# Halving the chunks between the column tiles in every block of a dropout, matrix product and layer norm

## The chip, the core and the metric

The kernel runs on one core of a Trainium2 chip. Its time is the device time of one execution in microseconds (us); lower is better. The kernel before was timed three times. The change keeps the inputs, the output and the arithmetic in float32.

Five engines work on the core, each through its own list of instructions: TensorE (PE in the profile; its weight loads are the row PEld), VectorE (DVE), ScalarE (ACT), GpSimd (POOL) and SyncE (SP). They meet at semaphores. Sixteen DMA engines move data between the device memory and the on-chip memory; SyncE and ScalarE each have a queue of DMAs.

## The reference

`x` is 8192 x 64, `adj` is 8192 x 8192 (its zeros are multiplied like all else), `u` is 8192 x 64.

```python
keep = (u >= 0.1).astype(x.dtype)
x_drop = x * keep / (1.0 - 0.1)
y = x + jnp.matmul(adj, x_drop)
m = jnp.mean(y, axis=-1, keepdims=True)
v = jnp.var(y, axis=-1, keepdims=True)
return (y - m) / jnp.sqrt(v + 1e-5)
```

`adj` has 268 MB, and each element is needed once.

## The kernel before

The 8192 rows of the output are 64 groups of 128 rows, and the 8192 terms of each sum are 64 chunks of 128. The host lays `adj` out anew so that each load reads one long stretch per partition.

*Multiplying.* The dropped x of a chunk (128 x 64) is the stationary operand; a stretch of `adj` (128 x up to 512 columns, a column being a row of the output) streams past it. As the stationary operand has only 64 columns, the array is split into two column tiles: tile 0 writes partitions 0 to 63 of the sums, tile 1 writes 64 to 127. In the full blocks and in NEXT both tiles have the same chunk and different output rows (`multiply`, L139 to L146): a block is 2 x 512 = 1024 rows. In the last group both tiles have the same 128 output rows and different chunks, q and 32 + q, a *pair* (`multiply_final`, L148 to L155); the two halves are added by a product with `join`, two unit matrices of 64 on top of one another (L195).

*Blocks.* There are seven full blocks of 8 groups, then NEXT (7 groups, 448 columns per tile), then the final group alone. A full block comes in 8 pieces of 8 chunks, 4 MB each, into 4 slots of `raw`; SyncE loads a slot again as soon as `multiplied` says that the piece in it is done (L116 to L119). NEXT has nine loads (L121 to L127), the final group six, of 10, 8, 6, 4, 2 and 2 pairs (L130 to L132), all into slot 0 and issued once that slot is free.

*After a block.* ScalarE copies the sums from `acc` to `sums` (L205). TensorE turns them, so that output rows lie on partitions: four products with `eye` (L157 to L161), and for NEXT three of these and two halves (L163 to L170). TensorE waits for the copy before the turn and goes on to the next block behind it. VectorE adds x (L235), takes mean and variance (L239, L243), GpSimd raises to the power -0.5 (L287), VectorE scales (L252), and ScalarE waits for that and stores the block from its own queue (L207 to L210).

*The end.* TensorE multiplies the first final piece, then turns NEXT and puts x of the final group into `final_turned` (L188 to L190), then multiplies the other five pieces. ScalarE's list at the end is: copy NEXT's sums, wait for NEXT's rows and store them, wait for the final products, copy them (L215 to L218). Then come the product with `join`, VectorE's and GpSimd's steps for one group and SyncE's store of 32 KB (L133, L134).

What sets the order is this list on each engine, written out by hand, and the semaphores.

Of the kernel before, what the change touches and what calls it, by code (L numbers as in the profile page):

```python
# [6 lines left out]
D = 64  # L7
CHUNKS = N // P
TILES = 2
DMA = 16  # L10


WIDTH = 512
GROUP = 8
BLOCKS = 7
PER_PIECE = 8
PIECES = CHUNKS // PER_PIECE
SLOTS = 4
ROUNDS = PIECES // SLOTS
# [3 lines left out]
NEXT_WIDTH = 448  # L23
NEXT_GROUP = 7
NEXT = [(0, 0, 8), (1, 8, 16), (2, 16, 24), (3, 24, 32), (0, 32, 40), (1, 40, 48), (2, 48, 55), (3, 55, 60),
        (3, 60, 64)]
NEXT_ROUND = [s for s, _, _ in NEXT].index(0, 1)


PAIRS = CHUNKS // TILES  # L30
FINAL = [(0, 10), (10, 18), (18, 24), (24, 28), (28, 30), (30, 32)]
# [5 lines left out]
def dropout_matmul_layernorm(nc, x, u, adj, adj_next, adj_final, out):  # L37
# [7 lines left out]
    with ExitStack() as ctx:  # L45
        def sbuf(name, shape):
            return ctx.enter_context(nc.sbuf_tensor(name, shape, fp32))
# [4 lines left out]
        def semaphore(name):  # L52
            return ctx.enter_context(nc.semaphore(name))
# [8 lines left out]
        rows = sbuf("rows", [P, GROUP, D])  # L62
        stats = sbuf("stats", [P, GROUP, 6])
        moments = sbuf("moments", [P, GROUP, 2])
        var_eps = sbuf("var_eps", [P, GROUP])
        minus_half = sbuf("minus_half", [P, GROUP])
        rstd = sbuf("rstd", [P, GROUP])
        normed = sbuf("normed", [P, GROUP, D])
# [8 lines left out]
        turned = psum("turned", [P, GROUP, D])  # L77
# [20 lines left out]
        final_done = semaphore("final_done")  # L98
# [6 lines left out]
        out_stored = semaphore("out_stored")  # L105
        final_stored = semaphore("final_stored")

        block = ctx.enter_context(nc.Block())

        @block.sync  # L110
        def _(sp):
            sp.dma_start(dropped[:, :, :], u_dram).then_inc(u_loaded, DMA)  # L112
            sp.dma_start(x_sb[:, :, :], x_dram).then_inc(x_loaded, DMA)  # L113
            for s in range(SLOTS):
                sp.dma_start(raw[:, s, :], adj[s]).then_inc(raw_loaded[s], DMA)  # L115
            with sp.Fori(1, BLOCKS * ROUNDS) as g:  # L116
                for s in range(SLOTS):
                    sp.wait_ge(multiplied, (g - 1) * SLOTS + s + 1)
                    sp.dma_start(raw[:, s, :], adj[g * SLOTS + s]).then_inc(raw_loaded[s], DMA)  # L119
            chunk = TILES * NEXT_WIDTH  # L120
            for n, (s, c0, c1) in enumerate(NEXT):  # L121

                first_in_slot = c0 if s != SLOTS - 1 or n < NEXT_ROUND else NEXT[-2][1]
                at = (c0 - first_in_slot) * chunk
                sp.wait_ge(multiplied, BLOCKS * PIECES - SLOTS + min(n, len(NEXT) - 2) + 1)
                sp.dma_start(raw[:, s, at:at + (c1 - c0) * chunk],
                             adj_next[:, c0 * chunk:c1 * chunk]).then_inc(next_loaded[n], DMA)  # L127

            sp.wait_ge(multiplied, BLOCKS * PIECES + NEXT_ROUND + 1)
            for n, (q0, q1) in enumerate(FINAL):  # L130
                sp.dma_start(raw[:, 0, q0 * TILES * P:q1 * TILES * P],
                             adj_final[:, q0 * TILES * P:q1 * TILES * P]).then_inc(final_loaded[n], DMA)  # L132
            sp.wait_ge(normed_ready, BLOCKS + 2)  # L133
            sp.dma_start(out_dram[:, (CHUNKS - 1) * D:], final_normed[:, :]).then_inc(final_stored, DMA)  # L134
            sp.wait_ge(final_stored, DMA)

        @block.tensor
        def _(pe):
            def multiply(s, at, c0, c1, width):  # L139
                for c in range(c0, c1):  # L140
                    for t in range(TILES):
                        start = at + ((c - c0) * TILES + t) * width
                        last = nc.tensor.matmul(acc[t * D:(t + 1) * D, 0:width], dropped[:, c, :],  # L143
                                                raw[:, s, start:start + width],
                                                start=(c == 0), stop=(c == CHUNKS - 1))
                return last  # L146

            def multiply_final(q0, q1):  # L148
                for q in range(q0, q1):
                    for t in range(TILES):  # L150
                        start = (q * TILES + t) * P
                        last = nc.tensor.matmul(final_acc[t * D:(t + 1) * D, 0:P], dropped[:, t * PAIRS + q, :],  # L152
                                                raw[:, 0, start:start + P],
                                                start=(q == 0), stop=(q == PAIRS - 1))
                return last  # L155

            def turn(groups):  # L157
                for i in range(groups // TILES):
                    last = nc.tensor.matmul(turned[:, i * TILES:(i + 1) * TILES, :], sums[:, i * P:(i + 1) * P],  # L159
                                            eye[:, :], start=True, stop=True)  # L160
                return last  # L161

            def turn_next():  # L163
                turn(NEXT_GROUP)

                for t in range(TILES):
                    last = nc.tensor.matmul(turned[t * D:(t + 1) * D, NEXT_GROUP - 1, :],
                                            sums[:, NEXT_WIDTH - D:NEXT_WIDTH], eye[:, t * D:(t + 1) * D],
                                            start=True, stop=True)
                return last  # L170

            pe.wait_ge(x_dropped, 1)
            pe.wait_ge(eye_ready, 1)
            pe.wait_ge(join_ready, 1)
            with pe.Fori(0, BLOCKS) as b:
                for i in range(PIECES):
                    pe.wait_ge(raw_loaded[i % SLOTS], (b * ROUNDS + i // SLOTS + 1) * DMA)
                    multiply(i % SLOTS, 0, i * PER_PIECE, (i + 1) * PER_PIECE, WIDTH).then_inc(multiplied, 1)
                pe.wait_ge(sums_ready, b + 1)
                turn(GROUP).then_inc(block_turned, 1)  # L180
            for n, (s, c0, c1) in enumerate(NEXT):
                pe.wait_ge(next_loaded[n], DMA)
                at = (c0 - NEXT[-2][1]) * TILES * NEXT_WIDTH if n == len(NEXT) - 1 else 0
                multiply(s, at, c0, c1, NEXT_WIDTH).then_inc(multiplied, 1)
            for n, (q0, q1) in enumerate(FINAL):
                if n == 1:
                    pe.wait_ge(sums_ready, BLOCKS + 1)
                    turn_next().then_inc(block_turned, 1)  # L188

                    nc.tensor.matmul(final_turned[:, 0:D], eye[:, :], x_sb[:, CHUNKS - 1, :], start=True, stop=False)  # L190
                pe.wait_ge(final_loaded[n], DMA)
                last = multiply_final(q0, q1)
            last.then_inc(final_multiplied, 1)
            pe.wait_ge(final_sums_ready, 1)
            nc.tensor.matmul(final_turned[:, 0:D], final_sums[:, :], join[:, :],  # L195
                             start=False, stop=True).then_inc(final_done, 1)

        @block.scalar
        def _(act):
# [7 lines left out]
            def store(b, groups):  # L207
                act.wait_ge(normed_ready, b + 1)
                act.dma_start(out_dram[:, b * GROUP * D:(b * GROUP + groups) * D],
                              normed[:, 0:groups, :]).then_inc(out_stored, DMA)  # L210

            for b in range(BLOCKS):
                take_sums(b, (b + 1) * PIECES, WIDTH)
                store(b, GROUP)
            take_sums(BLOCKS, BLOCKS * PIECES + len(NEXT), NEXT_WIDTH)  # L215
            store(BLOCKS, NEXT_GROUP)
            act.wait_ge(final_multiplied, 1)
            nc.scalar.copy(final_sums[:, :], final_acc[:, 0:P]).then_inc(final_sums_ready, 1)  # L218
            act.wait_ge(out_stored, (BLOCKS + 1) * DMA)

        @block.vector
        def _(dve):
# [8 lines left out]
            def normalise(b, groups):  # L231
                if b:
# [3 lines left out]
                                        x_sb[:, b * GROUP:b * GROUP + groups, :], ALU.add).then_inc(rows_ready, 1)  # L236
# [12 lines left out]
                if b:  # L249
                    dve.wait_ge(out_stored, b * DMA)  # L250
                for i in range(groups):
                    last = nc.vector.tensor_scalar(normed[:, i, :], rows[:, i, :], moments[:, i, 0:1],  # L252
                                                   rstd[:, i:i + 1], ALU.subtract, ALU.mult)
                last.then_inc(normed_ready, 1)

            for b in range(BLOCKS):
                normalise(b, GROUP)
            normalise(BLOCKS, NEXT_GROUP)

            dve.wait_ge(final_done, 1)  # L260
# [10 lines left out]
        def _(pool):  # L271
# [12 lines left out]
            for b in range(BLOCKS + 1):  # L284
                groups = GROUP if b < BLOCKS else NEXT_GROUP
# [39 lines left out]
```

## Time and profile before

| | us |
|---|---|
| median of three runs (lowest to highest) | 650.37 (650.14 to 650.54) |
| the profiled execution | 650.56 |
| its span, first to last instruction | 648.7 |
| TensorE busy, of the span | 503.8 |
| VectorE / ScalarE / GpSimd busy | 43.1 / 6.2 / 14.8 |
| share of 16 DMA engines' span that the load queue's packets take | 97.9% |

Busy times of engines overlap and don't add up. In the profile a float32 product counts as two MATMUL records, so the 128 records at L152 are 64 products of the final group. Lines such as L143 are lines of the kernel before. A time in brackets at the end of a timeline row is how long the engine stood idle before it, and behind the arrow is what released it. The granted clock (PEclk) is given as a share of 2.4 GHz; 0.50 is 1.2 GHz.

### The profile page before, as it was taken

How to read it: one execution, taken by the hardware profiler on the slowest of the kernel's cores; microseconds unless marked ns; L12 is line 12 of the kernel's file. 1: busy time of each engine (PE TensorE's matmuls, PEld its weight loads, DVE VectorE, ACT ScalarE, POOL GpSimd, SP SyncE). 2: the span in 40 equal slices, each digit the busy share in tenths (PEclk: the TensorE clock that was granted, in tenths of full speed). 3: DMA queues.
4: the chain of work that ended last, by engine and by line, in shares of the span. 5: the costliest groups of instructions: out<-in, count | busy, mean ns of one | idle time of the engine just before them, and what ended most of it. 6: DMA issues, size and time to landing. Idle time of an engine off the chain costs nothing.

```text
span 648.7 us, 5089 instructions
## 1 busy us (share of the span) xinstructions
PE 503.8 (78%) x2246; PEld 165.9 (26%) x2246; DVE 43.1 (7%) x211; ACT 6.2 (1%) x10; POOL 14.8 (2%) x19
## 2 busy tenths in 40 slices
PE   0586887777976878887886977888777878787797
PEld 0122222222221222222221322322222222232235
DVE  3100002000020000100011000200002000020003
ACT  0000000000000000000000000000000000000000
POOL 0000001000010000100000000100001000010001
PEclk9989989989999899978899888978899888998999
DMA  9999999999999999999999999999999999999994
GB/s 368 440 421 440 430 421 440 431 434 424 440 432 430 426 436 432 429 430 432 434 426 434 428 438 428 432 428 438 430 430 434 432 430 426 435 431 428 430 419 188
DMA packets 11815, 274.83 MB, mean 424 GB/s; under 512 B 1440, under 2 KB 1568, under 8 KB 2976
## 3 DMA queue, kind: packets, MB, share of 16 engines
q1 hardware_dynamic: 10656, 272.67, 97.9%
q10 hardware_dynamic: 1152, 2.06, 0.8%
q8 instruction: 5, 0.08, 0.0%
q14 instruction: 2, 0.02, 0.0%
HBM read 272.63 MB, written 2.10 MB: 424 GB/s over the span
## 4 chain that ended last, share of the span: by engine, by line
DMA 76%; PE 21%; issue 1%; SPq 1%; DVE 0%; POOL 0%; POOLq 0%; DVEq 0%
DMA raw<-adj_dram 68%; PE acc L143 21%; DMA raw<-adj_next_dram 9%; PE final_acc L152 0%; POOL rstd L287 0%; SPq L115 0%; DVE stats L239 0%; SPq L119 0%; PE turned L159 0%; DVE rows L235 0%; POOLq L45 0%; DVE moments L243 0%; SPq L113 0%; SPq L112 0%; DVE final_normed L267 0%
## 5 line engine op out<-in xcount | busy, mean ns | idle before, releaser
L143 PE MATMUL acc<-raw,dropped 128*64 128x512 f32 (+1 forms) x2048 | 486.6, 632 | 135.3 <-DMA raw<-adj_dram 124.5
L143 PEld LDWEIGHTS acc<-raw,dropped 128*64 128x64 f32 x2048 | 150.6, 146 | 465.6 <-issue 281.0
L235 DVE TENSOR_TENSOR rows<-turned,x_sb 128x512 f32<-128x512 f32 (+1 forms) x8 | 5.5, 683 | 575.7 <-PE turned L159 515.2
L287 POOL TENSOR_TENSOR rstd<-var_eps,minus_half 128x8 f32<-128x8 f32 (+1 forms) x8 | 13.0, 1623 | 627.1 <-DVE var_eps L246 627.1
L252 DVE TENSOR_SCALAR normed<-rows,moments,rstd 128x64 f32<-128x64 f32 x63 | 14.8, 308 | 14.0 <-POOL rstd L287 14.0
L159 PE MATMUL turned<-eye,sums 128*128 128x128 f32 x62 | 9.0, 288 | 4.8 <-ACT sums L205 4.8
L205 ACT COPY sums<-acc 128x512 f32<-128x512 f32 (+1 forms) x8 | 4.6, 579 | 628.7 <-PE acc L143 628.7
L159 PEld LDWEIGHTS turned<-eye,sums 128*128 128x128 f32 x62 | 7.5, 191 | 11.1 <-ACT sums L205 11.0
L239 DVE BATCH_NORM_STATS2 stats<-rows 128x6 f32<-128x64 f32 x63 | 8.8, 212 | 0.3
L152 PE MATMUL final_acc<-raw,dropped 128*64 128x128 f32 x128 | 7.4, 274 | 0.0
L152 PEld LDWEIGHTS final_acc<-raw,dropped 128*64 128x64 f32 x128 | 6.9, 137 | 0.7 <-DMA raw<-adj_final_dram 0.6
L243 DVE BATCH_NORM_AGGREGATE moments<-stats 128x2 f32<-128x6 f32 x63 | 5.1, 152 | 0.3
L228 DVE TENSOR_TENSOR dropped<-dropped,x_sb 128x4096 f32<-128x4096 f32 x1 | 4.4, 4424 | 2.7 <-DMA x_sb<-x_dram 2.7
L224 DVE TENSOR_SCALAR dropped<-dropped 128x4096 f32<-128x4096 f32 x1 | 2.3, 2293 | 8.6 <-DMA dropped<-u_dram 8.6
L195 PE MATMUL final_turned<-join,final_sums 128*128 128x64 f32 x2 | 0.4, 299 | 1.2 <-ACT final_sums L218 1.2
L246 DVE TENSOR_SCALAR var_eps<-moments 128x8 f32<-128x8 f32 (+1 forms) x8 | 1.4, 171 | 0.3
L205 ACT ACT_TABLE_LOAD x1 | 1.3, 1283 | 0.7 <-PEq L318 0.7
L195 PEld LDWEIGHTS final_turned<-join,final_sums 128*128 128x128 f32 x2 | 0.3, 188 | 1.5 <-ACT final_sums L218 1.5
L290 POOL TENSOR_TENSOR final_rstd<-final_var,minus_half 128x1 f32<-128x1 f32 x1 | 0.6, 550 | 3.6 <-DVE final_var L265 3.6
L190 PE MATMUL final_turned<-x_sb,eye 128*128 128x64 f32 x2 | 0.4, 299 | 0.0
L267 DVE TENSOR_SCALAR final_normed<-final_turned,final_moments,final_rstd 128x64 f32<-128x64 f32 x1 | 0.3, 344 | 0.7 <-POOL final_rstd L290 0.7
L218 ACT COPY final_sums<-final_acc 128x128 f32<-128x128 f32 x1 | 0.3, 267 | 9.1 <-DVE normed L252 9.1
(16 smaller groups left out, 3.0 us busy)
## 6 DMA issues: line engine op xcount, KB each, us to landing
raw<-adj_dram SPq DMA_DIRECT2D x56, 4096.0 KB, 31.5
raw<-adj_next_dram SPq DMA_DIRECT2D x6, 3584.0 KB, 28.3
raw<-adj_next_dram SPq DMA_DIRECT2D x1, 3136.0 KB, 25.3
raw<-adj_next_dram SPq DMA_DIRECT2D x1, 2240.0 KB, 23.5
dropped<-u_dram SPq DMA_DIRECT2D x1, 2048.0 KB, 7.8
x_sb<-x_dram SPq DMA_DIRECT2D x1, 2048.0 KB, 12.3
out_dram<-normed ACTq DMA_DIRECT2D x7, 256.0 KB, 14.1
raw<-adj_next_dram SPq DMA_DIRECT2D x1, 1792.0 KB, 27.4
```

What stands on the lines that cost most here:

```text
L143: last = nc.tensor.matmul(acc[t * D:(t + 1) * D, 0:width], dropped[:, c, :], raw[:, s, start:start + width], start=(c == 0), stop=(c == CH ...
L152: last = nc.tensor.matmul(final_acc[t * D:(t + 1) * D, 0:P], dropped[:, t * PAIRS + q, :], raw[:, 0, start:start + P], start=(q == 0), sto ...
L159: last = nc.tensor.matmul(turned[:, i * TILES:(i + 1) * TILES, :], sums[:, i * P:(i + 1) * P], eye[:, :], start=True, stop=True)
L205: nc.scalar.copy(sums[:, 0:width], acc[:, 0:width]).then_inc(sums_ready, 1)
L224: nc.vector.tensor_scalar(dropped[:, :, :], dropped[:, :, :], P_DROP, 1.0 / (1.0 - P_DROP), ALU.is_ge, ALU.mult).then_inc(drop_scaled, 1)
L228: nc.vector.tensor_tensor(dropped[:, :, :], dropped[:, :, :], x_sb[:, :, :], ALU.mult).then_inc(x_dropped, 1)
L235: nc.vector.tensor_tensor(rows[:, 0:groups, :], turned[:, 0:groups, :], x_sb[:, b * GROUP:b * GROUP + groups, :], ALU.add).then_inc(rows_r ...
L239: last = nc.vector.bn_stats(stats[:, i, :], rows[:, i, :])
L243: last = nc.vector.bn_aggr(moments[:, i, :], stats[:, i, :])
L246: nc.vector.tensor_scalar(var_eps[:, 0:groups], moments[:, 0:groups, 1], EPS, None, ALU.add).then_inc(var_ready, 1)
L252: last = nc.vector.tensor_scalar(normed[:, i, :], rows[:, i, :], moments[:, i, 0:1], rstd[:, i:i + 1], ALU.subtract, ALU.mult)
L287: nc.gpsimd.tensor_tensor(rstd[:, 0:groups], var_eps[:, 0:groups], minus_half[:, 0:groups], ALU.pow).then_inc(rstd_ready, 1)
```

## The change

All blocks are now multiplied as the final group was: both column tiles have the same output rows and the two chunks of a pair. A full block therefore has 512 rows (4 groups) and 32 pairs, in 4 pieces of 8 pairs, still 4 MB each. There are 15 such blocks, then NEXT with 384 rows (3 groups) in five loads of 10, 8, 6, 5 and 3 pairs, then the final group of 128 rows in seven loads of 8, 8, 6, 4, 3, 2 and 1 pairs. Every turn is a product with `join` (64 columns) instead of `eye` (128 columns), one per group.

ScalarE stores two blocks at a time, after every second block, from a `normed` with room for both. SyncE stores the last full block and NEXT together, and then the final group. The product that puts x of the final group into `final_turned` is moved ahead of the loop over the blocks.

```diff
-WIDTH = 512
-GROUP = 8
-BLOCKS = 7
-PER_PIECE = 8
+WIDTH = 512
+GROUPS = WIDTH // P
+BLOCKS = 15
+PER_PIECE = PAIRS // SLOTS
...
-NEXT = [(0, 0, 8), (1, 8, 16), (2, 16, 24), (3, 24, 32), (0, 32, 40), (1, 40, 48), (2, 48, 55), (3, 55, 60),
-        (3, 60, 64)]
+NEXT_WIDTH = 384
+NEXT = [(0, 0, 0, 10), (1, 10, 10, 18), (2, 18, 18, 24), (3, 24, 24, 29), (2, 23, 29, 32)]
...
-FINAL = [(0, 10), (10, 18), (18, 24), (24, 28), (28, 30), (30, 32)]
+FINAL = [(0, 8), (8, 16), (16, 22), (22, 26), (26, 29), (29, 31), (31, 32)]
...
+            sp.wait_ge(normed_ready, BLOCKS + 1)
+            stored = (BLOCKS - 1) * GROUPS
+            sp.dma_start(out_groups(stored, GROUPS + NEXT_GROUPS),
+                         normed[:, 0:GROUPS + NEXT_GROUPS, :]).then_inc(next_stored, DMA)
             sp.wait_ge(normed_ready, BLOCKS + 2)
...
+            def multiply(sum_bank, width, s, q_slot, q0, q1):
                 for q in range(q0, q1):
                     for t in range(TILES):
+                        start = ((q - q_slot) * TILES + t) * width
+                        last = nc.tensor.matmul(sum_bank[t * D:(t + 1) * D, 0:width], dropped[:, t * PAIRS + q, :],
+                                                raw[:, s, start:start + width],
+                                                start=(q == 0), stop=(q == PAIRS - 1))
...
+                for i in range(groups):
+                    last = nc.tensor.matmul(turned[:, i, :], sums[:, i * P:(i + 1) * P], join[:, :],
                                             start=True, stop=True)
...
+            nc.tensor.matmul(final_turned[:, 0:D], eye[:, :], x_sb[:, CHUNKS - 1, :], start=True, stop=False)
             with pe.Fori(0, BLOCKS) as b:
...
                 if n == 1:
                     pe.wait_ge(sums_ready, BLOCKS + 1)
-                    turn_next().then_inc(block_turned, 1)
-
-                    nc.tensor.matmul(final_turned[:, 0:D], eye[:, :], x_sb[:, CHUNKS - 1, :], start=True, stop=False)
+                    turn(NEXT_GROUPS)
...
             for b in range(BLOCKS):
+                take_sums(b, (b + 1) * SLOTS, WIDTH)
+                if b % STORED == STORED - 1:
+                    act.wait_ge(normed_ready, b + 1)
+                    act.dma_start(out_groups((b + 1 - STORED) * GROUPS, STORE_GROUPS),
+                                  normed[:, :, :]).then_inc(out_stored, DMA)
+            take_sums(BLOCKS, BLOCKS * SLOTS + len(NEXT), NEXT_WIDTH)
             act.wait_ge(final_multiplied, 1)
...
-                if b:
-                    dve.wait_ge(out_stored, b * DMA)
+                if b >= STORED:
+                    dve.wait_ge(out_stored, b // STORED * DMA)
```

## Rows read from the trace of the kernel before

**Rows 1.** The page: clock and bytes by slice, load queue, chain by engine.

```profile
PEclk9989989989999899978899888978899888998999
...
GB/s 368 440 421 440 430 421 440 431 434 424 440 432 430 426 436 432 429 430 432 434 426 434 428 438 428 432 428 438 430 430 434 432 430 426 435 431 428 430 419 188
...
q1 hardware_dynamic: 10656, 272.67, 97.9%
...
DMA 76%; PE 21%; issue 1%; SPq 1%; DVE 0%; POOL 0%; POOLq 0%; DVEq 0%
```

**Rows 2.** Timeline of TensorE at one block boundary: start us, us, instruction, idle before.

```profile
92.48 7.09 PE L143 MATMUL acc<-raw,dropped 128*64 128x512 f32 x32 [0.92 <-DMA raw<-adj_dram]
100.25 1.16 PE L159 MATMUL turned<-eye,sums 128*128 128x128 f32 x8 [0.69 <-ACT sums L205]
102.19 7.09 PE L143 MATMUL acc<-raw,dropped 128*64 128x512 f32 x32 [0.79 <-DMA raw<-adj_dram]
```

**Rows 3.** Chain of waits near its end: start us, us, what.

```profile
631.52 3.23 PE acc L143 x16
```

**Rows 4.** Timeline of all engines at the end.

```profile
597.41 6.23 PE L143 MATMUL acc<-raw,dropped 128*64 128x448 f32 x32 [0.90 <-DMA raw<-adj_next_dram]
...
634.61 2.40 PE L152 MATMUL final_acc<-raw,dropped 128*64 128x128 f32 x40
634.79 0.53 ACT L205 COPY sums<-acc 128x448 f32<-128x448 f32 x1 [64.71 <-PE acc L143]
...
636.94 0.94 PE L159 MATMUL turned<-eye,sums 128*128 128x128 f32 x6
...
637.81 0.34 PE L167 MATMUL turned<-eye,sums 128*64 128x64 f32 x4
...
638.07 0.43 PE L190 MATMUL final_turned<-x_sb,eye 128*128 128x64 f32 x2
...
638.44 5.02 PE L152 MATMUL final_acc<-raw,dropped 128*64 128x128 f32 x88
...
642.32 1.65 DVE L252 TENSOR_SCALAR normed<-rows,moments,rstd 128x64 f32<-128x64 f32 x7 [1.60 <-POOL rstd L287]
644.00 0.34 ACTq L209 DMA_DIRECT2D out_dram<-normed  x1
644.38 0.27 ACT L218 COPY final_sums<-final_acc 128x128 f32<-128x128 f32 x1 [9.05 <-DVE normed L252]
```

**Rows 5.** DMA view, issues by size: KB each, median us to landing.

```profile
raw<-adj_final_dram SPq DMA_DIRECT2D x1, 1280.0 KB, 22.4
...
raw<-adj_final_dram SPq DMA_DIRECT2D x1, 512.0 KB, 26.7
raw<-adj_final_dram SPq DMA_DIRECT2D x2, 256.0 KB, 26.9
```

**Rows 6.** The final loads' line: issue ns min/median/max, first and last start us.

```profile
L131 SPq DMA_DIRECT2D raw<-adj_final_dram x6: 328/432/433, 612.2 to 614.5; - x6
```

**Rows 7.** A stretch of 0.5 us: busy by engine; last PEclk, DMA share, GB/s.

```profile
640.50:641.00 0.50, 0.50 (x14) 0.50 (x10) 0.19 (x2) 0.00 (x0) 0.20 (x1) 1.00 0.08 29
```

**Rows 8.** Timeline of TensorE: a piece and two joined pieces at reduced clock.

```profile
82.77 8.78 PE L143 MATMUL acc<-raw,dropped 128*64 128x512 f32 x32 [2.63 <-DMA raw<-adj_dram]
...
278.85 16.80 PE L143 MATMUL acc<-raw,dropped 128*64 128x512 f32 x64 [3.10 <-DMA raw<-adj_dram]
```

**Rows 9.** Timeline of ScalarE at the first block: the store's issue.

```profile
107.92 0.38 ACTq L209 DMA_DIRECT2D out_dram<-normed  x1
```

**Rows 10.** The tile normed: its stores' time to landing.

```profile
DMA to landing us min/median/max: 1.9/14.1/14.5
```

**Rows 11.** Timeline at the start: TensorE's first piece.

```profile
23.24 7.17 PE L143 MATMUL acc<-raw,dropped 128*64 128x512 f32 x20 [23.24 <-DMA raw<-adj_dram]
```

**Rows 12.** Stretches of 1 us at the ends of one fall of the clock.

```profile
277.00:278.00 1.00, 0.00 (x0) 0.00 (x0) 0.00 (x0) 0.00 (x0) 0.00 (x0) 0.90 1.08 463
284.00:285.00 1.00, 1.00 (x6) 0.37 (x4) 0.00 (x0) 0.00 (x0) 0.00 (x0) 0.68 0.76 328
```

More of the change, by code:

```diff
@@ L115, in _ @@
                 sp.dma_start(raw[:, s, :], adj[s]).then_inc(raw_loaded[s], DMA)
-            with sp.Fori(1, BLOCKS * ROUNDS) as g:
+            with sp.Fori(1, BLOCKS) as b:
                 for s in range(SLOTS):
[L118 to L127, printed above, removed]
@@ new lines, in _ @@
+            for n, (s, q_slot, q0, q1) in enumerate(NEXT):
+                sp.wait_ge(multiplied, (BLOCKS - 1) * SLOTS + s + 1)
+                sp.dma_start(raw[:, s, (q0 - q_slot) * pair:(q1 - q_slot) * pair],
+                             adj_next[:, q0 * pair:q1 * pair]).then_inc(next_loaded[n], DMA)
+            sp.wait_ge(multiplied, BLOCKS * SLOTS + 1)
+            pair = TILES * P
+            for n, (q0, q1) in enumerate(FINAL):
+                sp.dma_start(raw[:, 0, q0 * pair:q1 * pair],
+                             adj_final[:, q0 * pair:q1 * pair]).then_inc(final_loaded[n], DMA)
@@ L135, in _ @@
+            sp.wait_ge(next_stored, DMA)
             sp.wait_ge(final_stored, DMA)
@@ L157, in turn @@
             def turn(groups):
[L158 to L168, printed above, removed]
+                for i in range(groups):
+                    last = nc.tensor.matmul(turned[:, i, :], sums[:, i * P:(i + 1) * P], join[:, :],
                                             start=True, stop=True)
-                return last
+                last.then_inc(block_turned, 1)
             pe.wait_ge(x_dropped, 1)
@@ L205, in take_sums @@
                 nc.scalar.copy(sums[:, 0:width], acc[:, 0:width]).then_inc(sums_ready, 1)
[L207 to L210, printed above, removed]
             for b in range(BLOCKS):
[L213 to L216, printed above, removed]
+                take_sums(b, (b + 1) * SLOTS, WIDTH)
[4 more added lines that the diff above has]
+            take_sums(BLOCKS, BLOCKS * SLOTS + len(NEXT), NEXT_WIDTH)
             act.wait_ge(final_multiplied, 1)
             nc.scalar.copy(final_sums[:, :], final_acc[:, 0:P]).then_inc(final_sums_ready, 1)
-            act.wait_ge(out_stored, (BLOCKS + 1) * DMA)
+            act.wait_ge(out_stored, BLOCKS // STORED * DMA)
         @block.vector
@@ L284, in _ @@
             for b in range(BLOCKS + 1):
[L285 removed]
+                groups = GROUPS if b < BLOCKS else NEXT_GROUPS
                 pool.wait_ge(var_ready, b + 1)
```

98 lines of the change are left out of this document (42 added, 56 removed).

## The prediction

> **What bounds the kernel now.** I read the page first: the slices and the queue line. The load queue's packets fill 97.9% of the 16 engines' span, and every slice but the first and the last moves 419 to 440 GB/s [rows 1]. The chain of waits says the same, DMA 76% of it. So the body is bound by reading 272 MB, which the change doesn't shorten, and TensorE only follows: in the timeline of one block boundary a piece of 512 columns takes 7.09 us, the next one arrives 9.71 us later (92.48 to 102.19), and even after the copy's wait (0.69) and the turn (1.16) TensorE stands 0.79 us before it [rows 2]. What can move is the end, where no load is left to hide behind. There I went through the timeline of the last 50 us line by line, then asked the DMA issues when each late load landed.
>
> The last full-width loads end when TensorE starts the last NEXT piece, 631.52 [rows 3]. Issue times and times to landing give the six final loads: the first at 612.2 + 22.4 = 634.6 (TensorE starts on it at 634.61), the last at 614.5 + 26.9 = 641.4 [rows 4 to 6]. In the half microsecond 640.5 to 641 the engines are only 8% busy [rows 7]. Call the last landing E = 641.4. One pair of chunks (128 KB) costs (641.4 - 631.5) / 32 = 0.31 us there. But TensorE multiplies the last 88 records (22 pairs) from 638.44 without a pause and ends at 643.46, 2.1 us after E: it is behind because ten pairs in the first final piece, the turn of NEXT and the product with x stood before them. Then ScalarE does not copy until 644.38: until 643.97 it waits for the rows of block 7 (VectorE's 642.32 + 1.65), then issues their store (0.34) [rows 4]. So the end has two losses behind the loads, 2.1 us of TensorE and 0.9 us of ScalarE's queue. From the start of that copy to the span's end, 648.7, it is 4.3 us.
>
> **The change part by part.**
>
> *Body.* 15 blocks of 4 pieces carry the same bytes as before in pieces of the same 4 MB (60 instead of 56, NEXT shrinks from 29.4 to 12.6 MB). Matmuls per MB are the same: two of 512 columns per 512 KB. Each boundary costs TensorE the 0.69 + 1.16 us of rows 2 (four turns stay four; with 64 columns instead of 128 they cost at most that), now every 4 pieces: 4 x 7.09 + 1.95 = 30.3 us against 4 x 9.71 = 38.8 us of loads; with half clock in every piece (8.78 us, [rows 8]) it would still be 37.1. I take 0; if the cover went, 8 boundaries x 1.95 = 15.6 us is the upper end, but this needs loads faster by a fifth. VectorE and GpSimd have 38.8 us for half the groups whose chain takes 107.92 - 101.41 = 6.5 us from the end of the turn to the store [rows 2, 9]: 0. Stores: seven of 256 KB on ScalarE's queue, as now in the stream; each lands 14 us after its issue [rows 10], and its half of `normed` is wanted again a block later: 0. SP's loop issues a load per freed slot as before; with four slots three loads of 9.71 us stand ahead of it when its predecessor lands, and after the multiplication (7.09 to 8.78) some 20 us of them are left, so a release 1.95 us later changes nothing: 0. ScalarE now waits for the rows only after odd blocks; queued behind is the copy of the next block, some 30 us later: 0. The product of x with eye goes ahead of the loop, while TensorE waits for the first piece (it starts at 23.24, released by that load and not by x [rows 11]): 0 at the front, and 0.37 us less at the end (638.07 to 638.44).
>
> *Loads at the end.* Same bytes, so E stays 641.4 and NEXT ends at 631.5. The seven final loads have 128 packets each, one per partition: one more load of 128 packets over 16 engines, with rows down to 1 KB. The two loads of 2 KB rows, issued 0.46 us apart, landed at 640.9 and 641.4 (614.0 and 614.5 + 26.9) [rows 5, 6]; I take 0.0 for the added one, 0.5 us (about one such spacing) as the upper end, nothing below 0. The Trainium skill speaks against it: "DMA: Bandwidth & Descriptors", section "Rules for kernel authors", wants 1 MiB or more per DMA and its "Anatomy" counts some 2 us of fixed time for each. By that price, paid for each in sequence, the added load would cost 2.0 us and the result would be 650.3, an estimate from that page; this trace disagrees, since the loads of 512, 256 and 256 KB, issued 0.46 us apart, land 0.5 to 0.7 us apart.
>
> SP issues the final loads after NEXT piece 0 is multiplied. That piece, 10 of 32 pairs, lands 22 x 3 x 0.31 = 20.5 us before 631.5, at 611.0; with a late boundary it is done by 619, the issues by 622.3: 9 us before its predecessors have landed. Cost 0.
>
> *TensorE at the end, by the new order.* 448 columns: 32 records in 6.23 us [rows 4], so a pair of chunks (4 records) of 384 columns takes 0.78 x 384 / 448 = 0.67 us, and its load 3 x 0.31 = 0.93. Piece 3 (5 pairs) lands 3 pairs before the end, 628.7, and takes till 632.05. Piece 4 (3 pairs) has landed, till 634.05. Copy (0.53 at 448 columns, taken whole): 634.7. Final piece 0 (8 pairs) lands at 631.5 + 2.5 = 634.0; a final pair takes 5.02 / 22 = 0.228 us, so till 635.9. Three turns: the three of before took 636.94 to 637.81, 0.87; with half the columns between 0.43 and 0.87. I take 0.87, because the weights loaded are the same 128 columns: till 636.75. The other 24 pairs take 5.47 us: 642.2. Their landings (636.5, 638.3, 639.6, 640.5, 641.1, 641.4) are each 0.2 to 0.8 us before TensorE needs them, so it runs through. Bounds: 641.4 + one pair 0.23 + drain = 641.7 if the turns cost half, 642.5 if each of the six waits costs 0.05.
>
> *ScalarE.* With the store on SP the copy follows at once: 642.27 instead of 644.38. What is late next is VectorE: its chain for NEXT took 638.2 to 643.97 = 5.8 us for 7 groups; for 3 it can't be longer, so at worst 636.75 + 5.8 = 642.5, when the copy of the final sums (642.27 + 0.27) ends and their last product is still to come. By groups it is some 3 us, till 640.
>
> *SyncE's store.* 224 KB behind the final loads on the same queue, issued at about 640, 0.34 us. Behind in order it adds 0 to E; interleaved, 1.9 us to landing [rows 10] less the end's latency, 0.6 us. I take 0, because the loads landed in the order of their issue. Queued behind it on SP is only the final store, which comes after VectorE's last steps, when SP is long free.
>
> **Sum.** Copy starts at 642.27: 644.38 - 642.27 = 2.1 us less, with 4.3 us behind it unchanged. Span 648.7 - 2.1 = 646.6; the profiled execution is 650.56, that is 1.86 outside its span: 648.45. The median, 650.37, lies 0.19 below the profiled execution, so 648.3.
>
> **Rivals.**
> 1. *The clock falls in the last stretch.* Since from 628.7 to 642.2 TensorE has no slack in my account, 1 us at 1.2 GHz instead of 2.4 there costs 0.5 us. A usual fall costs a piece 8.78 - 7.09 = 1.7 us [rows 2, 8]: 648.3 + 1.7 = 650.0. For it: the slices' clock row is below full in most slices [rows 1]. Against: the two in the rows come with pauses of 2.63 and 3.10 us [rows 8], and none follows the 0.9 us ones of rows 2; in my schedule the pauses between 611 and 642 are under 1 us, and before shows the clock at 1.00 in the last stretch, where TensorE ran on without such a pause [rows 7]. ("TensorE: Matmul & The Clock Gate", "HAM oscillation", in the Trainium skill puts the fall down to waits for DMA between bursts, which agrees; the forecast doesn't rest on it.)
> 2. *The other side: a long fall.* The clock was at half for nearly 7 us at 277.9 to 284.6 [rows 12], a loss of 3.4. In the same place it gives 648.3 + 3.4 = 651.7, slower. It decides from 4.2 us at half clock within these 13.5.
> 3. *Loads alone end it.* Turns at 0.43 and no waits: copy at 641.75, 647.8.
> 4. *The finer loads do nothing.* The waits between seven small pieces and 0.5 us for the added load eat TensorE's part, the last product ends at 643.46 as now, and only ScalarE's 0.9 us is gained: 649.5.
>
> **How the numbers follow.** Forecast 0.62 (its own range 647.8 to 648.9: the bounds of TensorE's end, the 0.5 us of the added load, and the 0.4 us over which the runs of before spread), rival 3 0.12, rival 1 0.12, rival 4 0.08, rival 2 0.06. The range from 647.4 to 650.0 holds the first three and rival 4; it leaves out rival 2 and part of rival 1. What this kernel's measurement can tell from no change is 0.2%, 1.3 us: faster means below 649.1. Forecast and rival 3 are faster with a little of 1 and 4: 0.76; the same 0.18; slower 0.06.
>
> **What would show it.** In the trace of after: the loads' last landing at 641.4 and the rate of the body unchanged; the final products running through from about 636.8 to 642.2, clock 1.00; ScalarE's copy within 0.1 us of their end; SP's 224 KB store at about 640 and landing before the last store is issued. I am wrong if the body's loads end elsewhere than at 641.4 by over 0.5 us, if a TensorE pause stands between the final pieces, or if the next thing behind the copy grows.

## The result, and the profile after

The changed kernel takes 648.27 us in the median of seven runs (647.96 to 648.88), the kernel before 650.31: 2.0 us less, ratio 0.9968, 95% interval 0.9958 to 0.9977. The forecast was 648.3. The profiled execution, 648.88 with a span of 647.0, is the slowest of the seven.

The page of the kernel after, load queue, beside [rows 1]:

```profile
q1 hardware_dynamic: 10944, 272.90, 98.2%
```

The body is as it was: the same 272 MB, the load queue 98.2% full. What moved is the end. Timeline of all engines of the kernel after (start us, us, instruction, idle before), beside [rows 4]; L152 carries both the blocks and the final group here, L160 is the turn:

```profile
602.59 8.78 PE L152 MATMUL acc<-raw,dropped 128*64 128x512 f32 x32 [2.62 <-DMA raw<-adj_dram]
...
612.05 1.10 PE L160 MATMUL turned<-join,sums 128*128 128x64 f32 x8 [0.69 <-ACT sums L197]
...
613.09 15.70 PE L152 MATMUL acc<-raw,dropped 128*64 128x384 f32 x96
...
629.10 5.38 PE L152 MATMUL acc<-raw,dropped 128*64 128x384 f32 x32 [0.31 <-DMA raw<-adj_next_dram]
...
634.36 1.97 PE L152 MATMUL final_acc<-raw,dropped 128*64 128x128 f32 x32
...
636.26 0.88 PE L160 MATMUL turned<-join,sums 128*128 128x64 f32 x6
...
637.07 5.46 PE L152 MATMUL final_acc<-raw,dropped 128*64 128x128 f32 x96
...
640.43 0.34 SPq L139 DMA_DIRECT2D out_dram<-normed  x1
642.58 0.27 ACT L207 COPY final_sums<-final_acc 128x128 f32<-128x128 f32 x1 [7.57 <-PE final_acc L152]
```

TensorE starts the final group at 634.36, turns NEXT from 636.26 to 637.07 and runs through the last 24 pairs until 642.53. ScalarE copies 0.05 us later, 1.8 us earlier than in [rows 4]. From the start of the copy to the end of the span it is 647.0 - 642.58 = 4.4 us, before 4.3. SyncE's store of the last full block and NEXT goes out at 640.43.

DMA issues of the kernel after by size, beside [rows 5] (its last final load, KB and us to landing), and the line that issues all seven, beside [rows 6] (issue times in ns, first and last start, then the shortest, median and longest time to landing):

```profile
raw<-adj_final_dram SPq DMA_DIRECT2D x1, 128.0 KB, 19.3
```

```profile
L134 SPq DMA_DIRECT2D raw<-adj_final_dram x7: 328/432/2252, 619.8 to 622.5; - x7
...
DMA to landing us min/median/max: 14.5/18.8/19.5
```

The first final load, the one with the shortest time, lands at 619.8 + 14.5 = 634.3, the last at 622.5 + 19.3 = 641.8: 0.4 later than before, in the longest of the seven runs. In a second profile of the same kernel, below, it is 641.5.

### The profile page after: what moved, and what is told of

Read it like the earlier page. It is cut to its first block, busy times and chain, and to the rows that moved or that the text cites. A ratio compares the mean times of both kernels' runs of the same rounds, so it can differ in the third digit from the quotient of the medians.

```text
span 647.0 us, 5290 instructions
## 1 busy us (share of the span) xinstructions
PE 507.6 (78%) x2306; PEld 172.8 (27%) x2306; DVE 48.2 (7%) x227; ACT 10.8 (2%) x18; POOL 17.8 (3%) x27
## 3 DMA queue, kind: packets, MB, share of 16 engines
q1 hardware_dynamic: 10944, 272.90, 98.2%
## 4 chain that ended last, share of the span: by engine, by line
DMA 76%; PE 22%; issue 1%; SPq 0%; another core or an unknown queue 0%; DVE 0%; POOL 0%; POOLq 0%; DVEq 0%
DMA raw<-adj_dram 73%; PE acc L152 21%; DMA raw<-adj_next_dram 3%; PE final_acc L152 0%; SPq L120 0%; SPq L124 0%; POOL rstd L276 0%; PE turned L160 0%; POOLq L46 0%; DVE stats L228 0%; SPq L118 0%; SPq L117 0%; DVE rows L224 0%; DVE final_normed L256 0%
## 5 line engine op out<-in xcount | busy, mean ns | idle before, releaser
L152 PE MATMUL acc<-raw,dropped 128*64 128x512 f32 (+1 forms) x2048 | 482.6, 627 | 107.0 <-DMA raw<-adj_dram 106.6
L152 PEld LDWEIGHTS acc<-raw,dropped 128*64 128x64 f32 x2048 | 149.8, 145 | 427.4 <-issue 278.1
L224 DVE TENSOR_TENSOR rows<-turned,x_sb 128x256 f32<-128x256 f32 (+1 forms) x16 | 6.7, 421 | 562.3 <-PE turned L160 562.3
L276 POOL TENSOR_TENSOR rstd<-var_eps,minus_half 128x4 f32<-128x4 f32 (+1 forms) x16 | 16.0, 1000 | 621.4 <-DVE var_eps L235 621.4
L160 PE MATMUL turned<-join,sums 128*128 128x64 f32 x126 | 17.5, 281 | 10.3 <-ACT sums L197 10.3
L160 PEld LDWEIGHTS turned<-join,sums 128*128 128x128 f32 x126 | 15.3, 191 | 23.7 <-ACT sums L197 23.5
L197 ACT COPY sums<-acc 128x512 f32<-128x512 f32 (+1 forms) x16 | 9.3, 580 | 623.7 <-PE acc L152 623.7
L152 PE MATMUL final_acc<-raw,dropped 128*64 128x128 f32 x128 | 7.4, 274 | 0.0
L152 PEld LDWEIGHTS final_acc<-raw,dropped 128*64 128x64 f32 x128 | 6.9, 137 | 0.6 <-DMA raw<-adj_final_dram 0.5
L235 DVE TENSOR_SCALAR var_eps<-moments 128x4 f32<-128x4 f32 (+1 forms) x16 | 2.7, 170 | 0.5
## 6 DMA issues: line engine op xcount, KB each, us to landing
raw<-adj_next_dram SPq DMA_DIRECT2D x1, 3072.0 KB, 27.4
raw<-adj_next_dram SPq DMA_DIRECT2D x1, 2304.0 KB, 24.5
```

The costliest lines, as they stand in the source:

```text
L152: last = nc.tensor.matmul(sum_bank[t * D:(t + 1) * D, 0:width], dropped[:, t * PAIRS + q, :], raw[:, s, start:start + width], start=(q == ...
L160: last = nc.tensor.matmul(turned[:, i, :], sums[:, i * P:(i + 1) * P], join[:, :], start=True, stop=True)
L197: nc.scalar.copy(sums[:, 0:width], acc[:, 0:width]).then_inc(sums_ready, 1)
L224: nc.vector.tensor_tensor(rows[:, 0:groups, :], turned[:, 0:groups, :], x_sb[:, b * GROUPS:b * GROUPS + groups, :], ALU.add).then_inc(rows ...
L235: nc.vector.tensor_scalar(var_eps[:, 0:groups], moments[:, 0:groups, 1], EPS, None, ALU.add).then_inc(var_ready, 1)
L276: nc.gpsimd.tensor_tensor(rstd[:, 0:groups], var_eps[:, 0:groups], minus_half[:, 0:groups], ALU.pow).then_inc(rstd_ready, 1)
```

## The experiments

All times are medians of 5 to 12 runs, with the ratio to the kernel before or its 95% interval behind them; the kernel before, measured beside each, is 650.35 to 650.44.

### The kernel before: what each part brings there

**e1_sp_store.** NEXT's rows are stored by SyncE instead of ScalarE.

```diff
+            sp.wait_ge(normed_ready, BLOCKS + 1)
+            sp.dma_start(out_dram[:, BLOCKS * GROUP * D:(BLOCKS * GROUP + NEXT_GROUP) * D],
+                         normed[:, 0:NEXT_GROUP, :]).then_inc(next_stored, DMA)
...
-            store(BLOCKS, NEXT_GROUP)
```

> The kernel before with one edit: SyncE, not ScalarE, stores the rows of NEXT. Theory A (ScalarE's list held the copy of the final sums by 0.9 us, as the prediction had it): the copy starts at 643.5 instead of 644.38, the time is 649.4. Theory B (that wait hid another one as long, VectorE being busy with NEXT's rows until 643.97): the copy starts early but VectorE's last steps don't move, 650.0 to 650.3.

Measured: 649.51, ratio 0.9987 [0.9978, 0.9996]. Timeline of the end:

```profile
638.15 5.03 PE L157 MATMUL final_acc<-raw,dropped 128*64 128x128 f32 x88
...
642.03 1.65 DVE L256 TENSOR_SCALAR normed<-rows,moments,rstd 128x64 f32<-128x64 f32 x7 [1.60 <-POOL rstd L291]
643.22 0.27 ACT L222 COPY final_sums<-final_acc 128x128 f32<-128x128 f32 x1 [8.18 <-PE final_acc L157]
```

The copy starts at 643.22, within 0.1 us of the last product and before VectorE has scaled NEXT's rows (643.68). Theory A holds: ScalarE's list had held the copy, 0.84 us.

**e7_x_early.** The product of x with eye stands ahead of the loop, nothing else.

```diff
+            nc.tensor.matmul(final_turned[:, 0:D], eye[:, :], x_sb[:, CHUNKS - 1, :], start=True, stop=False)
             with pe.Fori(0, BLOCKS) as b:
...
-                    nc.tensor.matmul(final_turned[:, 0:D], eye[:, :], x_sb[:, CHUNKS - 1, :], start=True, stop=False)
```

> The kernel before with one edit: the product of x with eye stands ahead of the loop. Theory A (while ScalarE stores NEXT's rows ahead of its copy, that store alone sets the copy at 644.4, and TensorE's end, 0.3 to 0.5 us earlier, is hidden): 650.3, no change, the copy still behind the store. Theory B (the parts of the sum add up whatever their order): 0.34 us earlier, 650.0, as the same edit brought between the two runs with SyncE's store (649.51 and 649.17).

Measured: 650.27, ratio 0.9998 [0.9989, 1.0007]. Timeline of the end:

```profile
631.18 3.23 PE L143 MATMUL acc<-raw,dropped 128*64 128x448 f32 x16 [0.33 <-DMA raw<-adj_next_dram]
...
637.63 4.98 PE L152 MATMUL final_acc<-raw,dropped 128*64 128x128 f32 x88
...
643.65 0.34 ACTq L209 DMA_DIRECT2D out_dram<-normed  x1
644.03 0.27 ACT L218 COPY final_sums<-final_acc 128x128 f32<-128x128 f32 x1 [9.05 <-DVE normed L252]
```

TensorE is done at 642.61, and the copy waits until 644.03 for ScalarE's own store. From the start of NEXT's last piece to the copy it is 12.85 us, before it is 644.38 - 631.52 = 12.86: the gain of TensorE is wholly hidden. Theory A.

**e8_sp_store_x_early.** Both edits.

> The kernel before with two edits: SyncE stores the rows of NEXT, and the product of x with eye stands ahead of the loop. Beside the first edit alone (649.5 measured): Theory A (TensorE bounds the copy there, and the product costs what it cost behind the turn in the kernel after, 0.2 us): 649.2 to 649.3, since VectorE, busy with NEXT's rows until 643.7, stops it there. Theory B (it costs the 0.37 us between 638.07 and 638.44 that the prediction took): 649.1.

Measured: 649.17 [0.9972, 0.9989], so the second edit is worth 0.34 us as soon as the first one has laid it bare. The start of VectorE's final statistics:

```profile
643.81 0.22 DVE L265 BATCH_NORM_STATS2 final_stats<-final_turned 128x6 f32<-128x64 f32 x1
```

The copy starts at 642.93, and now VectorE is the next in line: its final statistics start at 643.81, when NEXT's seven groups are done (642.25 + 1.65 = 643.90, the records overlap a little), with no wait for TensorE left. The time lies between the two theories' figures and doesn't decide between them; the trace has both in it.

**e10_e8_fine_final.** e8 with the seven final loads of the kernel after.

```diff
-FINAL = [(0, 10), (10, 18), (18, 24), (24, 28), (28, 30), (30, 32)]
+FINAL = [(0, 8), (8, 16), (16, 22), (22, 26), (26, 29), (29, 31), (31, 32)]
```

> The kernel before with SyncE's store of NEXT, the product of x ahead of the loop, and the seven final loads of the kernel after (8, 8, 6, 4, 3, 2, 1 pairs). Without the last edit 649.17 was measured. Theory A (with 448 columns in NEXT, TensorE's backlog ends when the load of 10 pairs lands, and VectorE is busy with seven groups until 643.9, so finer loads bring nothing here, though the same edit taken back from the kernel after cost 0.6): 649.1 to 649.2. Theory B (the finer loads are worth their 0.6 us by themselves): 648.6.

Measured: 648.93 [0.9968, 0.9986], 0.24 less than e8: neither theory. Timeline of the end:

```profile
636.28 0.94 PE L164 MATMUL turned<-eye,sums 128*128 128x128 f32 x6
...
637.31 5.41 PE L157 MATMUL final_acc<-raw,dropped 128*64 128x128 f32 x96
...
643.57 0.23 DVE L265 BATCH_NORM_STATS2 final_stats<-final_turned 128x6 f32<-128x64 f32 x1 [0.26 <-PE final_turned L200]
```

The turn moves ahead by the two pairs taken from the first load, so VectorE is done with NEXT in time again and waits 0.26 us for TensorE; that little is what the finer loads bring in this kernel. In the kernel after the same edit is worth more, as e4 shows.

### The kernel after: what it costs to take each part back

**e2_act_store.** ScalarE stores the end, ahead of its copy of the final sums.

```diff
+            act.wait_ge(normed_ready, BLOCKS + 1)
+            stored = (BLOCKS - 1) * GROUPS
+            act.dma_start(out_groups(stored, GROUPS + NEXT_GROUPS),
+                          normed[:, 0:GROUPS + NEXT_GROUPS, :]).then_inc(next_stored, DMA)
             act.wait_ge(final_multiplied, 1)
```

> The kernel after with one edit: ScalarE stores the end (the last full block and NEXT) ahead of its copy of the final sums, as in the kernel before. Theory A (the move of the store to SyncE is worth 0.9 us in the changed kernel): 649.2. Theory B (in the changed kernel NEXT has 3 groups, VectorE has scaled them 2 us before the final products end, and ScalarE has issued the store by 640.8, so the move is worth nothing there): 648.3, with the copy within 0.1 us of the last product.

Measured: 648.25 [0.9955, 0.9979]. Timeline of the end:

```profile
636.64 5.46 PE L147 MATMUL final_acc<-raw,dropped 128*64 128x128 f32 x96
...
640.00 0.34 ACTq L203 DMA_DIRECT2D out_dram<-normed  x1
642.15 0.27 ACT L206 COPY final_sums<-final_acc 128x128 f32<-128x128 f32 x1 [7.57 <-PE final_acc L147]
```

ScalarE has issued its store at 640.34 and then waits 1.8 us for the last product. The move to SyncE, worth 0.84 us in the kernel before, is worth nothing here: with three groups in NEXT instead of seven its rows are ready in time, whoever stores them.

**e3_x_late.** The product of x with eye behind the turn again.

> The kernel after with one edit: the product of x with eye stands behind the turn of NEXT again. Theory A (TensorE runs through from the turn to the last product and so bounds the end): 0.3 to 0.4 us later, 648.6 to 648.7. Theory B (the last loads bound it and TensorE has time left): 648.3.

Measured: 648.46 [0.9960, 0.9982], 0.1 to 0.2 above the kernel after, which the times alone can't tell from nothing. The timeline can:

```profile
635.38 0.88 PE L160 MATMUL turned<-join,sums 128*128 128x64 f32 x6
...
636.10 0.39 PE L182 MATMUL final_turned<-x_sb,eye 128*128 128x64 f32 x2
...
636.41 5.46 PE L152 MATMUL final_acc<-raw,dropped 128*64 128x128 f32 x96
...
641.92 0.27 ACT L207 COPY final_sums<-final_acc 128x128 f32<-128x128 f32 x1 [7.80 <-PE final_acc L152]
```

From the turn's start to the next final product it is 1.03 us, in the kernel after 637.07 - 636.26 = 0.81. So the product costs 0.22 us, and the copy still follows the last product at once. Theory A in kind, with a smaller size.

**e4_coarse_final.** The six final loads of before.

> The kernel after with one edit: the six final loads of before (10, 8, 6, 4, 2 and 2 pairs). Theory A (only the first final load matters: with 10 pairs instead of 8 it lands 0.6 us later, while TensorE has nothing else, and the small ones at the end are there before TensorE wants them): 0.3 to 0.6 us later, 648.6 to 648.9, with a pause of TensorE before the first final product. Theory B (the small last loads are what counts): TensorE waits for the last load of 2 pairs, 648.5, with a pause at the end and none at the first. Theory C (the sizes don't matter): 648.3.

Measured: 648.88 [0.9968, 0.9986], 0.5 to 0.6 above. Timeline of the end:

```profile
634.56 2.40 PE L152 MATMUL final_acc<-raw,dropped 128*64 128x128 f32 x40 [0.47 <-DMA raw<-adj_final_dram]
...
637.71 5.02 PE L152 MATMUL final_acc<-raw,dropped 128*64 128x128 f32 x88
...
642.78 0.27 ACT L207 COPY final_sums<-final_acc 128x128 f32<-128x128 f32 x1 [8.16 <-PE final_acc L152]
```

TensorE stands 0.47 us before its first final product, waiting for the load of ten pairs, and then runs without a pause to 642.73. Theory A: the first of the final loads counts, not the small ones at the end; TensorE waits for none of these, in e4 as little as in the kernel after.

**e5_next_fine.** NEXT's last loads are 4, 2, 1 and 1 pairs instead of 5 and 3.

```diff
-NEXT = [(0, 0, 0, 10), (1, 10, 10, 18), (2, 18, 18, 24), (3, 24, 24, 29), (2, 23, 29, 32)]
+NEXT = [(0, 0, 0, 10), (1, 10, 10, 18), (2, 18, 18, 24), (3, 24, 24, 28), (2, 22, 28, 30), (3, 26, 30, 31), (3, 26, 31, 32)]
```

> The kernel after with one edit: NEXT's last loads are finer (10, 8, 6, 4, 2, 1, 1 pairs instead of 10, 8, 6, 5, 3). Theory A (two things bound TensorE's start on the final group at the same time: its own backlog from NEXT's fourth load on, and the landing of the first final load of 8 pairs): the backlog goes, TensorE then waits for the first final load, and the time stays at 648.2 to 648.3. Theory B (the backlog alone bounds it): 0.7 us earlier, 647.6.

Measured: 648.40 [0.9957, 0.9980]. Timeline of the end:

```profile
633.35 0.48 ACT L197 COPY sums<-acc 128x384 f32<-128x384 f32 x1 [23.33 <-PE acc L152]
...
634.04 1.97 PE L152 MATMUL final_acc<-raw,dropped 128*64 128x128 f32 x32 [0.73 <-DMA raw<-adj_final_dram]
...
642.25 0.27 ACT L207 COPY final_sums<-final_acc 128x128 f32<-128x128 f32 x1 [8.43 <-PE final_acc L152]
```

NEXT's sums are there about 0.7 us before the first final load lands; TensorE stands 0.73 us for it and ends where it ended. Theory A.

**e5_next_final_fine.** The same, and the first final load halved: 4, 8, 6, 5, 4, 3, 1 and 1 pairs.

> The kernel after with NEXT's last loads finer (10, 8, 6, 4, 2, 1, 1 pairs) and the first final load halved (4, 8, 6, 5, 4, 3, 1, 1 pairs). Theory A (backlog and first final load bound the end together; without both TensorE has caught up, and the landing of the last load bounds it): 0.3 to 0.4 us earlier than after, 647.9, with TensorE pausing for loads among the final pieces. Theory B (four more loads cost the stream what TensorE gains, or SyncE's issues are held up, as the seventh final one of after was for 2.2 us): 648.3 or later, with a last landing beyond 641.9.

Measured: 648.59 [0.9962, 0.9984], no gain. Timeline of the end, then SyncE's timeline where it issues the last loads, and the landing of the last one:

```profile
633.33 1.04 PE L152 MATMUL final_acc<-raw,dropped 128*64 128x128 f32 x16
...
635.29 6.98 PE L152 MATMUL final_acc<-raw,dropped 128*64 128x128 f32 x112
...
640.05 1.99 PEld L152 LDWEIGHTS final_acc<-raw,dropped 128*64 128x64 f32 x36 [0.20 <-DMA raw<-adj_final_dram]
642.33 0.27 ACT L207 COPY final_sums<-final_acc 128x128 f32<-128x128 f32 x1 [8.30 <-PE final_acc L152]
```

```profile
623.70 2.03 SPq L134 DMA_DIRECT2D raw<-adj_final_dram  x1
```

```profile
626.92 0.77 SPq L134 DMA_DIRECT2D raw<-adj_final_dram  x1
```

```profile
raw<-adj_final_dram SPq DMA_DIRECT2D x1, 128.0 KB, 14.7
```

TensorE has caught up: it begins the final group a microsecond earlier, and its last 112 records take 6.98 us instead of 112 x 0.057 = 6.4, so it waits for loads in between. The last such wait that the timeline shows ends at 640.05; from there the weights of the last 36 records, nine pairs, go in without another. The last load lands at 626.92 + 14.7 = 641.6, and the products end 0.65 us behind it, at 642.27. So half of theory A is there: TensorE pauses for loads among the final pieces. The other half is not: the last landing does not bound it, since the 0.65 us are pairs that were waiting already. In the kernel after the same distance is 642.53 - 641.8 = 0.7, with TensorE running through. SyncE's issues were held up, as theory B said, but the last landing is not later for it.

**e6_turn_four.** Each of the 15 turns is done four times.

```diff
-                turn(GROUPS)
+                turn(GROUPS, 4)
```

> The kernel after with one edit: in each of the 15 full blocks the turn is done four times over (the same four products into the same place), 3.3 us more of TensorE per block, 49 us in all. Theory A (the load stream covers the boundaries, as the prediction had it for the eight added ones): 648.3, at most 0.5 us later where the last block's boundary delays NEXT. Theory B (the boundaries are on the path, or hold slots back): 15 x 3.3 = 49 us later, or a good part of it.

Measured: 648.78 [0.9970, 0.9987], 0.4 to 0.5 us more for 15 x 2.7 = 40 us more of TensorE (four turns take 3.79 us, one 1.10). Timeline of the end:

```profile
609.79 3.79 PE L159 MATMUL turned<-join,sums 128*128 128x64 f32 x32 [0.69 <-ACT sums L196]
...
613.50 20.86 PE L152 MATMUL acc<-raw,dropped 128*64 128x384 f32 x128
...
634.19 1.92 PE L152 MATMUL final_acc<-raw,dropped 128*64 128x128 f32 x32
...
642.36 0.27 ACT L206 COPY final_sums<-final_acc 128x128 f32<-128x128 f32 x1 [7.47 <-PE final_acc L152]
```

Theory A: the loads cover the boundaries. Only the last one is seen a little: NEXT then has no pause from 613.50 to 634.2, and the last product ends 642.31 - 641.3 = 1.0 us behind the last landing (624.1 + 17.2) instead of 0.7. That is 0.3 of the 0.4 to 0.5; the rest no trace shows. One of the twelve runs took 651.88, the others 648.44 to 649.01; it was not profiled, and its cause is open. My expectation had sized the three added turns too high (3.3 us).

**e11_act_sqrt and e12_after_again.** The last group's root on ScalarE and a reciprocal on VectorE instead of an addition and GpSimd's power; and the kernel after unchanged.

```diff
+            act.wait_ge(moments_ready, BLOCKS + 2)
+            nc.scalar.activation(final_var[:, :], final_moments[:, 1:2], SQRT, bias=eps[:, :],
+                                 scale=1.0).then_inc(final_var_done, 1)
...
-            nc.vector.tensor_scalar(final_var[:, :], final_moments[:, 1:2], EPS, None, ALU.add).then_inc(var_ready, 1)
+            dve.wait_ge(final_var_done, 1)
+            nc.vector.reciprocal(final_rstd[:, :], final_var[:, :]).then_inc(rstd_ready, 1)
...
-            nc.gpsimd.tensor_tensor(final_rstd[:, :], final_var[:, :], minus_half[:, 0:1],
-                                    ALU.pow).then_inc(rstd_ready, 1)
```

> The kernel after with the last group's root taken by ScalarE (square root of variance plus 1e-5, its table loaded at the start) and a reciprocal on VectorE, in place of VectorE's addition and GpSimd's power. Theory A (what stands behind the last products is all on the path): the 0.85 us between the end of the variance (643.82) and the last scaling (644.67) becomes about 0.55 to 0.6, so 0.25 to 0.3 us earlier than the kernel after in the same call, 648.0. Theory B (something else, a store or a wait of SyncE, sets the end): no change.

> The kernel after, unchanged, beside the other runs of this call: 648.2 to 648.4. It gives the run with ScalarE's root its neighbour, and a second profile, in which the copy of the final sums should again start within 0.1 us of the last product's end and the last landing lie 0.6 to 0.8 us before it.

Measured: 647.99 [0.9949, 0.9976] with ScalarE's root, 648.39 [0.9957, 0.9981] for the kernel after. Timelines of the two ends:

```profile
642.93 0.18 DVE L263 BATCH_NORM_AGGREGATE final_moments<-final_stats 128x2 f32<-128x6 f32 x1
643.14 0.29 ACT L217 ACTIVATE final_var<-final_moments,eps 128x1 f32<-128x1 f32 x1 [1.01 <-DVE final_moments L263]
...
643.74 0.34 DVE L268 TENSOR_SCALAR final_normed<-final_turned,final_moments,final_rstd 128x64 f32<-128x64 f32 x1
```

```profile
636.72 5.46 PE L152 MATMUL final_acc<-raw,dropped 128*64 128x128 f32 x96
...
642.23 0.27 ACT L207 COPY final_sums<-final_acc 128x128 f32<-128x128 f32 x1 [7.58 <-PE final_acc L152]
...
643.28 0.18 DVE L252 BATCH_NORM_AGGREGATE final_moments<-final_stats 128x2 f32<-128x6 f32 x1
...
643.74 0.55 POOL L279 TENSOR_TENSOR final_rstd<-final_var,minus_half 128x1 f32<-128x1 f32 x1 [4.48 <-DVE final_var L254]
644.32 0.34 DVE L256 TENSOR_SCALAR final_normed<-final_turned,final_moments,final_rstd 128x64 f32<-128x64 f32 x1 [0.66 <-POOL final_rstd L279]
```

From the end of the variance to the last scaling it is 643.74 - 643.11 = 0.63 us instead of 644.32 - 643.46 = 0.86: 0.23 us, next to the 0.25 to 0.3 expected; the medians differ by 0.4, the rest is within the runs' spread. It has the lowest median of all kernels here, below both medians of the kernel after (648.27 and 648.39). The second profile of the kernel after agrees with the first: copy 0.05 us behind the last product (642.18), which ends 0.7 us behind the last landing, 622.2 + 19.3 = 641.5.

## Why the prediction came out, and where it didn't

*Body.* 0 predicted for eight more boundaries, for the pairing of chunks and for the stores: the load queue stays full and e6 shows that even 40 us more of TensorE cost only 0.4 to 0.5. Held. Two figures on the way were wrong without weight: a boundary of 0.69 + 1.16 us is 1.85, not 1.95, and the load queue's 10944 packets belong to 76 transfers, 144 each and not 128.

*Loads at the end.* E at 641.4 predicted, 641.8 and 641.5 in the two profiles. The added load cost nothing that can be seen: from the landing of NEXT's last load to the last landing it is 10.0 us within 0.1 with six final loads (before, 604.1 + 27.4 = 631.5 to 641.4; e4, 609.8 + 21.7 = 631.5 to 641.4) and with seven (second profile of after, 611.4 + 20.1 = 631.5 to 641.5). The Trainium skill's 2 us of fixed time ("DMA: Bandwidth & Descriptors", "Anatomy", for a DMA that GpSimd issues; these are SyncE's) don't show here as a price of the added load. The seventh issue was held for 2.25 us on SyncE, which I had not foreseen; it still ended 17 us ahead of its landing.

*TensorE.* Predicted: final group from 634.0, turn till 636.75, end 642.2, no pause. Shown: 634.36, 637.07, 642.53 in the first profile and 634.01, 636.72, 642.18 in the second. Held in its order, and in the second profile to 0.1 us. Two terms were off. The product of x, taken at 0.37, is worth 0.22 here (e3). And the landings were said to be 0.2 to 0.8 us ahead of TensorE; the prediction's own times give 0.25 to 0.6, and in the second profile, with 5.46 / 24 = 0.23 us a pair, it is 0.1 to 0.3. So products faster by more than that would have had to wait for loads. Rival 3 let the end follow the last landing by 0.3 us; in the three profiles it follows by 0.65 to 0.7 (after, e12, e5_next_final_fine), with TensorE running through its last pairs. How close it can come no run shows, and none reached 647.8 with the edits tried.

*ScalarE.* This step failed as it was put. I booked 0.9 us to the move of the store to SyncE. That is what it is worth in the kernel before (e1, 0.84), and the copy in the changed kernel does start when the last product ends. But it does so with the store left on ScalarE as well (e2, 648.25): NEXT's three groups are scaled 2 us before the last product. The sum came out right because I took the difference between two ends of one list; its two parts, 1.2 of TensorE and 0.9 of ScalarE, are not two edits' worth. From the side of before, the steps are 0.84 (store), 0.34 (x, and 0 without the store), 0.24 (loads) and about 0.6 for what is left; from the side of after, taking them back costs 0, 0.1 to 0.2 and 0.5 to 0.6. The traces of e10 and e12 say where the last 0.6 lies. From NEXT's last load to the turn it is 636.28 - 631.38 = 4.9 us in e10, where TensorE starts on that load at 631.38 as soon as it has landed, and 635.91 - 631.5 = 4.4 in e12, where it lands at 611.4 + 20.1: the backlog of NEXT is 0.5 shorter. And from the turn to the next final product it is 637.31 - 636.28 = 1.03 us instead of 0.81. No run separates the width of NEXT from the sizes of its loads or from the pairing of chunks, so which of them shortens the backlog stays open. That the median is met within 0.03 us is luck: the same kernel gave 648.39 in e12, and its runs spread over 0.9 us.

*SyncE's store.* Issued at 640.43, forecast about 640, and moved behind the loads. Stretches of 0.5 us of the kernel after, last columns clock, DMA share, GB/s, beside [rows 7]:

```profile
639.00:639.50 0.50, 0.50 (x14) 0.50 (x12) 0.00 (x0) 0.00 (x0) 0.50 (x1) 1.00 0.26 100
...
640.50:641.00 0.50, 0.50 (x14) 0.50 (x12) 0.00 (x0) 0.00 (x0) 0.00 (x0) 1.00 0.09 35
641.50:642.00 0.50, 0.50 (x14) 0.50 (x12) 0.00 (x0) 0.00 (x0) 0.00 (x0) 1.00 0.80 301
```

The loads have all but ended at 640.5 to 641 (9% busy), and from 641.5 to 642 the engines are 80% busy again, with most of the store's 224 KB. The last landing is no later for it (the 10.0 us above), so its price is 0. In e2 the same store on the other queue cost nothing either.

*Rivals 1 and 2.* The clock stays at 1.00 from 612 to the end in the profile of after. A fall did come right ahead of it, behind a pause of 2.62 us, in the last piece of the last full block (8.78 us at 602.59; the clock is at 0.50 from 604 to 607). It was made good in NEXT: TensorE then runs from 612.05 to 628.8 without a pause, and has caught up at 629.10, where it waits 0.31 us for NEXT's fourth load. Neither rival was tested by a run of its own.

*Rival 4.* The finer loads do something: e4 gives back 0.5 to 0.6. It is the first load that does it, not the waits between the small ones.

## What to carry to other kernels

Where a stream of loads covers the body, look for gains only behind its last landing, and write that end down as a list per engine: the time is a maximum over these lists, so an edit can be worth 0.8 us in one kernel and 0 in the next one. Take each edit both ways, alone into the old kernel and out of the new one; where the two differ, another list was the longer one. Size the last loads so that TensorE's backlog and the landings end together; here they were 0.1 to 0.3 us apart, and finer loads for NEXT, or for both, then gained nothing (e5_next_fine, e5_next_final_fine).

## What the runs showed of the hardware that I had not expected

SyncE's issue of a load can be held for microseconds while others are under way. In the kernel after the seventh final issue, the tenth with NEXT's last three, takes until 619.80 + 5.00 = 624.8; NEXT's third load, the oldest, is issued at 600.01 and lands 24.5 us later, at 624.5. The kernel before, with three and six, has no issue over 0.43 us [rows 6], and the same holds of e4 and e8, with six final loads; in e10, which is e8 with seven, the last issue is held 6.12 us. But a tenth load is not the rule, as e6 shows, in SyncE's timeline at its fifth final issue:

```profile
622.01 1.60 SPq L134 DMA_DIRECT2D raw<-adj_final_dram  x1
```

Seven loads are under way there, NEXT's last three and four final ones. Nor does the landing of the oldest end the hold: in e6 the hold ends at 623.61 and the oldest lands at 601.1 + 22.8 = 623.9; in e10 it ends at 616.47 + 6.12 = 622.6 and the oldest lands at 596.5 + 25.2 = 621.7; in e5_next_final_fine a second hold ends at 625.73, where no load lands. What the queue waits for is open.

The last landing is not set by all 16 DMA engines at work. From 639.0 to 639.5 they are 26% busy on average and move 100 GB/s, from 640.5 to 641 9% and 35 GB/s, while loads land until 641.8; the kernel before has 8% in the same place [rows 7]. By these shares (an estimate, 0.26 and 0.09 of 16) about four engines, then one or two, still have loads to finish. Which ones, and why they are behind, no view here shows.

The product of x costs 0.22 us behind a turn of full products (e3), but 0.47 us where it stands between two products on column tiles: in e1 the turn with it takes 638.15 - 636.65 = 1.50 us, in e8 without it 637.90 - 636.87 = 1.03. The Trainium skill says in "TensorEngine Tiling (Array Packing)", section "Key Properties", that a change of the tiling mode drains TensorE; the 0.25 us more agree with that, but no run here takes the change of mode by itself.
